# Expert weights split during selection and routing, constants loaded early, two-part row maxima, and an output copy inside the expert block

### What is the reference?

```python
mod = (_silu(L0_c) @ L0_wmod).reshape(L0_c.shape[0], 6, 1, -1)
sa, ca, ga, sb, cb, gb = (mod[:, j] for j in range(6))
ga = (2 * (ga >= 0) - 1) * jnp.maximum(jnp.abs(ga), 0.25)     # gb likewise
# x: (2, 2048, 256), 16 heads of 16
h = _layernorm(x) * (1 + ca) + sa
# Q, K, V = h @ W.T + b, split into B*H = 32 heads
_, top_idx = jax.lax.top_k(jnp.linalg.norm(Q, axis=2), 409)
scores = jnp.einsum('bud,bld->bul', Q_sel, K) * scale
out_sel = softmax(scores) @ V          # zero for the rows that are not selected
x = x + ga * (out @ Wo.T + bo)
h = _layernorm(x) * (1 + cb) + sb
probs = jax.nn.softmax(h @ router_w + router_b)               # 8 experts, top 2, gates renormalized
y = relu(h @ w1[e] + b1[e]) @ w2[e] + b2[e]                   # w1: (8,256,1024), w2: (8,1024,256)
x = x + gb * sum over the two experts of gate * y
```

### Which lines change?

- **Selection**: the sync engine loads 16 pieces of the weights (experts 0 to 3) into a ring of four, ScalarE writes the f16 high part and scales the piece in place, GpSimd subtracts. All constants of routing are loaded behind them. The weight tiles are allocated before selection; tiles of selection and attention (`lane1`, `col1`, `kt`, `prob`) are laid over the half that belongs to experts 4 to 7.
- **Routing**: only the odd tiles handle a weight piece (16 of them, experts 4 to 7); the waits for constants are gone.
- **Projection**: 4 of the 6 blocks of the modulation are computed, and they stay in one tile, so the trip through DRAM (`mod_d`) is gone.
- **Attention**: the maximum is held in two bf16 parts; the contraction has 98 rows. One reciprocal replaces two.
- **Copy**: the copy to the output is issued by the sync engine and ScalarE in the expert block, after their own waits for the scatters.

```diff
@@ project_block
-                for i in range(6):
-                    b, c = divmod(i, 3)
+                for i in range(4):
+                    b, c = divmod(i, 2)
                     wait(pe, mod_done, i - 1)
                     for k in range(KD):
-                        last = pe.matmul(..., cst["wmod"][:, k, c * 512:(c + 1) * 512], ...)
+                        last = pe.matmul(..., cst["wmod"][:, k, (c + 1) * 512:(c + 2) * 512], ...)
@@ select_block
-                sp.dma_start(io["mod_d"], cst["mod"][:, :, :]).then_inc(mod_saved, 16)
+                for i in range(WFIRST, WLAST):                       # 0, 16
+                    wait(sp, wlo_done, i - WFIRST - WR + 1)          # WR = 4
+                    sp.dma_start(raw_tile(wraw[i % WR], i), raw_of(io, i)).then_inc(w_here[i % WR], 16)
+                sp.dma_start(cst["wo"], ...).then_inc(const_here, 16)
...
+                sp.wait_ge(const_here, 16 * (5 + E))
                 sp.wait_ge(cleared, 16 * CLEARS)
@@ select_block, gpsimd, behind its constants
+                for i in range(WFIRST, WLAST):
+                    pool.wait_ge(scaled_done, i - WFIRST + 1)
+                    pool.tensor_tensor(weight_part(cst, i, 1), raw_tile(wraw[i % WR], i), weight_part(cst, i, 0), ALU.subtract).then_inc(wlo_done, 1)
+            @block.scalar
+            def _(act):
+                for i in range(WFIRST, WLAST):
+                    act.wait_ge(w_here[i % WR], 16 * ((i - WFIRST) // WR + 1))
+                    act.activation(weight_part(cst, i, 0), raw_tile(wraw[i % WR], i), ACT.Copy, scale=WSCALE).then_inc(whi_done, 1)
+                    act.wait_ge(whi_done, i - WFIRST + 1)
+                    act.activation(raw_tile(wraw[i % WR], i), raw_tile(wraw[i % WR], i), ACT.Copy, scale=WSCALE).then_inc(scaled_done, 1)
@@ attend_block
-        prob = sb("prob", [P, TPB, TOP], F32)
+        prob = half1[:, 0:2 * TPB * TOP].bitcast(F32).rearrange("p (t q) -> p t q", t=TPB)
-        kt = [sb(f"kt{i}", [P, L], BF16) for i in range(U)]
+        kt = [cst["w2"][:, E // 2 + i, 0:FB // 2, :, :].rearrange("p b a n -> p (b a n)").bitcast(BF16) for i in range(U)]
                     step(dve.tensor_copy(mpart[:, :, 0], mneg[:, :]))
-                    step(dve.tensor_tensor(mrest[:, :], mneg[:, :], mpart[:, :, 0], ALU.subtract))
-                    step(dve.tensor_copy(mpart[:, :, 1], mrest[:, :]))
-                    step(dve.tensor_tensor(mrest[:, :], mrest[:, :], mpart[:, :, 1], ALU.subtract))
-                    step(dve.tensor_copy(mpart[:, :, 2], mrest[:, :]))
+                    step(dve.tensor_tensor(mpart[:, :, 1], mneg[:, :], mpart[:, :, 0], ALU.subtract))
-                    for c0, c1, q in ((0, FULL, P), (FULL, QT, QTAIL)):
-                        dve.reciprocal(recip[0:q, c0:c1], f[0:q, c0:c1, HD]).then_inc(read_done, 1)
+                    dve.reciprocal(recip[:, :], f[:, :, HD]).then_inc(read_done, 1)
-                    pe.matmul(tile_bank(j)[:, 0:TOP], kt[u][0:KR + 3, j * P:(j + 1) * P], qt[u][0:KR + 3, 0:TOP],
+                    pe.matmul(tile_bank(j)[:, 0:TOP], kt[u][0:KR + 2, j * P:(j + 1) * P], qt[u][0:KR + 2, 0:TOP],
@@ route_block
-                sp.dma_start(wo[:, :, :], ...)      # and mod, bo, rw, rb, b1n, 8 of b2
-                    wait(sp, wlo_done, t - 3)
...
-                    sp.dma_start(dst, src).then_inc(w_here[c], 16)
+                    if c % 2:
+                        wait(sp, wlo_done[c // 2], t // 4)
...
-                pe.wait_ge(const_here, 16 * (6 + E))
-                    act.activation(wpart(e, c, 0), piece(c), ACT.Copy, scale=WSCALE).then_inc(whi_done, 1)
+                    if c % 2:
+                        act.wait_ge(w_here[c // 2], 16 * (t // 4 + 1))
+                        act.activation(part_of(t, c, 0), piece(c), ACT.Copy, scale=WSCALE).then_inc(whi_done[c // 2], 1)
-                def cut(t, c):
-                    dve.wait_ge(whi_done, t + 1)
-                    dve.scalar_tensor_tensor(out=wpart(t // 4, c, 1), in0=piece(c), scalar=WSCALE, in1=wpart(t // 4, c, 0), ...)
+                def low_part(t, c):
+                    if c % 2:
+                        dve.wait_ge(whi_done[c // 2], t // 4 + 1)
+                        dve.scalar_tensor_tensor(out=part_of(t, c, 1), in0=piece(c), scalar=WSCALE, in1=part_of(t, c, 0), ...)
@@ expert_block
+        def copy(eng, half):
+            eng.wait_ge(y_saved[0], 16 * SUB * ((TILES + 1) // 2))
+            eng.wait_ge(y_saved[1], 16 * SUB * (TILES // 2))
+            for c in range(half, COPIES, 2):
+                eng.dma_start(out[c], acc[c]).then_inc(copied[half], 16)
+            eng.wait_ge(copied[half], 16 * COPIES // 2)
-def copy_block(nc, ctx, io, cst):
```

More of the change, by code:

```diff
@@ L110, in row_of, with raw_of, raw_tile, weight_part @@
     return t.rearrange("p a d -> p (a d)")
+WCH = 1024
+PIECES = 4
+def raw_of(io, i):
+    e, c = divmod(i, PIECES)
+    if c < 2:
+        return io["w1"].rearrange("e (k p) f -> p e k f", p=P)[:, e, c, :]
+    return io["w2"].rearrange("e (s b p) n -> p e s b n", p=P, s=2)[:, e, c - 2, :, :]
+def raw_tile(a, i):
+    return a[:, :] if i % PIECES < 2 else a[:, :].rearrange("p (b n) -> p b n", n=D)
+def weight_part(cst, i, part):
+    e, c = divmod(i, PIECES)
+    if c < 2:
+        return cst["w1"][:, e, c, part, :]
+    return cst["w2"][:, e, (c - 2) * FB // 2:(c - 1) * FB // 2, part, :]
 class Chain:
@@ L363, in _ @@
                 row = lambda j: mod[:, :, j * D:(j + 1) * D]
-                dve.wait_ge(mod_done, 6)
-                dve.tensor_scalar(row(4), row(4), 1.0, None, ALU.add)
+                dve.wait_ge(mod_done, 4)
+                dve.tensor_scalar(row(2), row(2), 1.0, None, ALU.add)
                 step = Chain(dve, fixed)
-                for j in (2, 5):
+                for j in (0, 3):
                     dve.tensor_scalar(sgn[:, :, :], row(j), 0.0, 2.0, ALU.is_ge, ALU.mult)
@@ L478, in _ @@
                 pe.wait_ge(cst["rows_here"], 16)
-                for i in range(6):
-                    b, c = divmod(i, 3)
+                for i in range(4):
+                    b, c = divmod(i, 2)
                     wait(pe, mod_done, i - 1)
                     for k in range(KD):
-                        last = pe.matmul(p_mod[i % 2][:, :], cst["silub"][:, k * B + b, :], cst["wmod"][:, k, c * 512:(c + 1) * 512], start=(k == 0), stop=(k == KD - 1))
+                        last = pe.matmul(p_mod[i % 2][:, :], cst["silub"][:, k * B + b, :], cst["wmod"][:, k, (c + 1) * 512:(c + 2) * 512], start=(k == 0), stop=(k == KD - 1))
                     last.then_inc(mod_ps, 1)
@@ L526, in select_block @@
         lanef = sb("lanef", [P, TPB, N], F32)
-        lane1 = sb("lane1", [P, GN, TPB, GH, SLOT_L], F16)
-        col1 = sb("col1", [P, SLOT_C, TPB, N], F16)
+        lane1 = cst["w1"][:, E // 2:, :, :, :].rearrange("p e k a f -> p (e k a f)").rearrange("p (g t h l) -> p g t h l", g=GN, t=TPB, h=GH)
+        half2 = cst["w2"][:, E // 2:, :, :, :].rearrange("p e b a n -> p (e b a n)")
+        col1 = half2[:, 0:TPB * N * SLOT_C].rearrange("p (c t n) -> p c t n", t=TPB, n=N)
         p_id = ps("p_id", [P, GN, SLOT_C, GH], F32)
@@ L534, in select_block @@
         per_seg = TPB // SEG
-        cleared, mod_saved = sem("cleared"), sem("mod_saved")
+        cleared, spare_saved, const_here = sem("cleared"), sem("spare_saved"), sem("const_here")
+        WR = 4
+        wraw = [half2[:, 2 * (WR + i) * WCH:2 * (WR + i + 1) * WCH].bitcast(F32) for i in range(WR)]
+        w_here, whi_done, scaled_done, wlo_done = [sem(f"w_here{i}") for i in range(WR)], sem("whi_done"), sem("scaled_done"), sem("wlo_done")
+        WFIRST, WLAST = 0, E * PIECES // 2
         W, CLEARS = D, 8
@@ L544, in _ @@
                     sp.dma_start(attn[c], cst["zero"][:, 0:W].unsqueeze(1).broadcast_to([P, NT // CLEARS, W])).then_inc(cleared, 16)
-                sp.dma_start(io["mod_d"], cst["mod"][:, :, :]).then_inc(mod_saved, 16)
-                sp.dma_start(io["q3_d"][B * L * H:, :], cst["zero"][:, 0:HELD * HD // 2].bitcast(BF16)).then_inc(mod_saved, 16)
-                sp.wait_ge(mod_saved, 32)
+                sp.dma_start(io["q3_d"][B * L * H:, :], cst["zero"][:, 0:HELD * HD // 2].bitcast(BF16)).then_inc(spare_saved, 16)
+                for i in range(WFIRST, WLAST):
+                    wait(sp, wlo_done, i - WFIRST - WR + 1)
+                    sp.dma_start(raw_tile(wraw[i % WR], i), raw_of(io, i)).then_inc(w_here[i % WR], 16)
+                sp.dma_start(cst["wo"], io["Wo"].rearrange("(m p) i -> p m i", p=P)).then_inc(const_here, 16)
+                sp.dma_start(cst["bo"], io["bo"].rearrange("(a n) -> a n", a=1).broadcast_to([P, D])).then_inc(const_here, 16)
+                sp.dma_start(cst["rw"], io["router_w"].rearrange("(k p) e -> p k e", p=P)).then_inc(const_here, 16)
+                sp.dma_start(cst["rb"], io["router_b"].rearrange("(a n) -> a n", a=1).broadcast_to([P, E])).then_inc(const_here, 16)
```

(106 more changed lines are left out.)

20 lines of the change are left out of this document (6 added, 14 removed).

### Where does the old version spend its time?

One profiled execution on the slowest core, in us unless ns is written; L12 is line 12 of the kernel. 1 busy time (PEld: TensorE's weight loads), 2 busy tenths in 40 slices (PEclk: granted clock), 3 DMA queues, 4 the chain that ended last, 5 costly groups with the idle time before them and its releaser, 6 DMA issues. The chain is left out here.

```text
span 1337.3 us, 29836 instructions
## 1 busy us (share of the span) xinstructions
PE 1056.1 (79%) x7678; PEld 653.4 (49%) x7679; DVE 971.2 (73%) x2481; ACT 614.7 (46%) x1367; POOL 621.5 (46%) x648
## 2 busy tenths in 40 slices
PE   7997101399999999999736672499999999999991
PEld 4443101133333333333225550188888888888881
DVE  3766579888888888888338877667777777777770
ACT  2777000067777777777525540044444444444440
POOL 0688300444555555553328981134444444545531
PEclk9999555589999999999869875599999999999996
DMA  6244500211111111111079970012232323222325
GB/s 204 99 162 145 210 0 0 53 28 34 44 42 37 34 42 42 34 38 28 4 234 305 314 237 1 24 28 46 47 47 47 47 47 47 47 47 47 47 33 141
DMA packets 84803, 104.17 MB, mean 78 GB/s; under 512 B 17040, under 2 KB 72016, under 8 KB 84496
## 3 DMA queue, kind: packets, MB, share of 16 engines
q1 hardware_dynamic: 61616, 77.32, 18.4%
q0 software_dynamic: 21632, 23.11, 10.9%
q10 hardware_dynamic: 1504, 3.15, 0.7%
HBM read 63.30 MB, written 44.42 MB: 81 GB/s over the span
## 5 line engine op out<-in xcount | busy, mean ns | idle before, releaser
L846 DVE TENSOR_REDUCE attend_mxh<-attend_p_a 128x1 f32<-128x512 f32 x416 | 263.5, 684 | 50.3 <-PE attend_p_a L981 45.9
L920 ACT ACTIVATE attend_prob<-attend_p_b 128x409 f32<-128x409 f32 x480 | 231.7, 515 | 99.8 <-PE attend_p_b L997 94.9
L1641 ACT ACTIVATE expert_hr<-expert_p,b1t 128x256 f32<-128x256 f32 x312 | 131.0, 471 | 224.8 <-PE expert_p L1592 224.8
L1553 POOL DMA_INDIRECT acc_d<-expert_ys,expert_drop x78 | 129.8, 1665 | 208.1 <-DVE expert_ys L1673 180.1
L1606 PE MATMUL expert_p<-w,expert_hhi 128*128 x1248 | 213.9, 273 | 5.8 <-DVE expert_hlo L1698 4.6
L1592 PE MATMUL expert_p<-expert_xhi,w 128*128 128x256 f16 x1248 | 214.6, 275 | 3.6 <-DVE expert_xlo L1681 1.5
L1606 PE MATMUL expert_p<-w,expert_hlo 128*128 x624 | 170.1, 273 | 0.0
L997 PE MATMUL attend_p_b<-attend_qt,attend_kt 99*128 99x409 bf16 x480 | 164.2, 346 | 0.3 <-ACT attend_prob L920 0.3
L801 POOL DMA_INDIRECT attn_d<-attend_outs,idx x96 | 93.8, 977 | 145.9 <-DVE attend_otail L874 126.4
L981 PE MATMUL attend_p_a<-attend_kt,attend_qt 96*128 96x512 bf16 x384 | 151.0, 397 | 7.2 <-DVE attend_mxh L846 4.9
L1606 PEld LDWEIGHTS expert_p<-w,expert_hhi 128*128 128x128 f16 x1248 | 121.9, 98 | 29.3 <-issue 12.5
(11 more groups left out here) (299 smaller groups left out, 1717.4 us busy)
## 6 DMA issues: line engine op xcount, KB each, us to landing
route_wraw<-in_L_ffn_w SPq DMA_DIRECT2D x32, 512.0 KB, 5.5
q_d<-project_q SPq DMA_DIRECT2D x32, 256.0 KB, 2.1
k_d<-project_k SPq DMA_DIRECT2D x48, 128.0 KB
attend_kt<-k_d SPq DMA_DIRECT2D x32, 192.0 KB, 2.9
x<-in_L_attn_x SPq DMA_DIRECT2D x8, 512.0 KB, 10.6
attn_d<-zero SPq DMA_DIRECT2D x8, 512.0 KB, 5.7
attend_kt<-k_d SPq DMA_DIRECT2D x32, 128.0 KB, 3.0
route_ain<-attn_d SPq DMA_DIRECT2D x32, 128.0 KB, 4.9
```

Of the source, the lines that this page charges most:

```text
L846: dve.tensor_reduce(mxh[:, c, k:k + 1], chunk_bank(a)[:, :], AX, ALU.max).then_inc(a_done, 1)
L920: act.activation(prob[:, j, :], tile_bank(j)[:, 0:TOP], ACT.Exp, scale=SCALE).then_inc(prob_done, 1)
L1553: pool.indirect_dma_start(out=io["acc_d"], out_offset=bass.IndirectOffsetOnAxis(ap=drop[u][:, s:s + 1], axis=0), in_=ys[u][:, s, :], in_of ...
L1641: act.activation(hr[g % 2][:, f, :], p_1[g][:, f, :], ACT.Relu, bias=cst["b1t"][:, bass.ds(e * FB + 2 * g + f, 1)], scale=1.0 / WSCALE).th ...
```

### How long did it take before?

| what | us |
|---|---|
| median of 3 runs (lowest, highest) | 1340.1 (1339.38, 1342.72) |
| the profiled execution: its own time / its span | 1339.05 / 1337.3 |
| projection ends, first instruction of selection | 142.85 |
| last instruction of selection, first DMA issue of attention | 247.35, 248.87 |
| last issue of attention (POOL L807), first DMA issue of routing | 668.90, 674.50 |
| routing loop, its 32 tiles | about 688.9 to 799.3 |
| last scatter issued by the expert block, first issue of the copy | 1315.68, 1321.34 |
| DVE L859, L860, L861, L862 of one head, from 452.26: busy | 0.16, 0.18, 0.17, 0.27 |

### Did it help?

Run time went down by 2.5%.

The changed kernel takes 1305.48 us (median of 4 runs, 1301.92 to 1307.98) against 1339.74 us before (median of 4 runs): ratio 0.9748, 95% interval 0.9731 to 0.9765. The profiled execution took 1301.92 us with a span of 1300.2 us.

A forecast was written before the change was run, and what follows sets the result against it. It took stages to have different limits: GpSimd in the routing loop, TensorE in projection, VectorE's chain in selection and nearly in attention. Terms 14 + 11 + 3.6 + 9 + 2 - 5, about 35 us less, gave 1305 us, 8 in 10 between 1291 and 1319.

The forecast's parts named there:

- Start of routing, forecast 11 us: Start of routing: without its loads of constants, most of the 14.4 us before the first transpose goes, 11 us saved.
- Routing loop, forecast 14 us: Routing loop: even tiles lose cut, 512 KB piece and GpSimd's slowdown; sixteen tiles at 0.85 us less, 14 us saved.
- Attention, forecast 9 us: Attention: VectorE loses three small steps and a reciprocal; 0.3 us counted for each of 32 heads, 9 us saved.
- Selection, forecast 5 us of loss: Selection: GpSimd's 16 subtractions and the loads beside VectorE's chain may slow it; 5 us charged.
- Projection, forecast 3.6 us: Projection, bound by TensorE: 8 of 24 records of the modulation go, 3.6 us saved.
- the merged copy, forecast 2: Copy to the output: merging it saves 2 us of barrier.
- The strongest way to be slower: Selection's counts at half speed, routing 3.3 us a tile, attention gains nothing, weights late: about 1345 us; slower 0.02.

### Why was the prediction right?

The kernel went from 1339.74 to 1305.48 us (ratio 0.9748, 0.9731 to 0.9765). The main cause: four stages that lie one behind the other on the path each lost time, 49 us together (attention 18.5, routing loop 16.0, start of routing 11.6, projection 3.0) and the end 2.6, and selection gave 15 us back. The prediction of 1305 us summed the same stages and met the total. Two of its terms, attention and selection, were mis-sized by about 10 us in opposite directions, so part of the agreement is luck.

- **Start of routing, forecast 11 us, measured 11.6.** Before, all engines waited at the start of routing for 14 small loads, the tile's own loads were issued behind them, and the first tile was transposed 14.4 us after the first issue. With the constants loaded in selection it was 2.8 us. No one waits for them there: with the loads kept and only GpSimd's subtractions taken out, selection took 106.1 us, against 106.0 before the change.
- **Routing loop, forecast 14 us, measured 16.0 (110.4 to 94.4 us for 32 tiles).** The size was right, the reason only in part. The prediction put it down to GpSimd, whose 0.72 us adds took 1.71 us beside VectorE's 1.2 to 1.6 us cuts of the weights, and expected 2.45 us for a tile without a cut and 3.3 us for one with; two neighbouring tiles took 2.28 and 3.31 us. With the old cuts put back and no loads the loop took 108.9 us, which bears this out. But with the old loads put back and no cuts it took 103.0 us, at a DMA share of 1.02 and 339 GB/s: the transfers were a second limit, which the prediction did not price. Both had to be halved for the full gain. The Trainium skill, page "DMA: Bandwidth & Descriptors", section "Where 436 GB/s comes from", gives about 358 GB/s as the limit of one core between HBM and SBUF, as half of what two cores share. The 339 GB/s here lie below it, and no run here shows whether that limit, or the DMA engines' own time, was what bound the loop.
- **Attention, forecast 9 us, measured 18.5: the step that was sized too small.** The largest score of each query is now kept in two bf16 parts instead of three, which takes three small steps from VectorE's chain in each head. The prediction saw that this chain sits in front of six maxima that TensorE waits for, but counted only 0.3 us a head. With the maximum cut into three parts again, attention took 16.0 us longer, 0.50 us a head, out of 0.71 us by which the chain had grown, and TensorE's loads waited 25.4 us for the maxima instead of 2.3. By busy time TensorE was the fuller engine before (349 of 355 us, VectorE 300), yet most of what left VectorE's chain came through. About 15 of the 18.5 us lie in the steady heads, which repeat from run to run. The rest lies at the two ends of the stage, where the clock granted to TensorE differed too (0.83 against 1.00 in ten microseconds near the end), so the share of the chain there is open.
- **Selection, forecast 5 us of loss, measured 15.0: the other one.** The prediction looked at the long instructions and asked whether the counts of 0.75 us would slow down. They did not, at 746 ns in both kernels. What slowed were two of the shortest instructions of the loop, of 128x3 and 128x1 integers: 162 to 810 ns and 159 to 544 ns on average, 2050 ns at worst, which is nearly the length of one subtraction of GpSimd (2128 ns). Eleven of the 30 instances, those that met a subtraction, make 15.5 us of it. With the subtractions left out and loads and ScalarE's work kept, both were back at 0.16 us, selection took 106.1 us, and the kernel 1287.45 us. The Trainium skill, page "SBUF — State Buffer", section "Who interferes with whom", states that a VectorE instruction with two SBUF inputs contends with a GpSimd instruction that reads SBUF. It also leaves the form of `tensor_scalar` that writes out its accumulator, which the counts use, out of those that can take the pair of ports shared with GpSimd. Both agree with this trace: 2050 ns for the one, 746 ns unchanged for the other.
- **Projection, forecast 3.6 us, measured 3.0; the merged copy, forecast 2, measured 2.6.** TensorE was the limit at the start of projection, and 8 of 24 records of 0.45 us each went. The copy is issued 2.3 us after the last scatter's issue ends, where a barrier and a new block took 5.7 us; 0.8 us of that went again in a longer copy. These two were read from the traces and not put back alone, and the end of projection came between 139.0 and 140.0 us in five kernels with the same program up to there.

The strongest way to be slower, selection at half speed and nothing gained in attention and the loop, needed the counts to slow down, and they did not. Its numbers were off as well: the three counts of a turn, 15 times, are 33.4 us of VectorE before (37.3 with the reads of the accumulators) and not 45, and 45 us more with the gains at the start of routing, in projection and in the copy kept would have been about 1368 us, not 1345. The subtractions ended 66 us before VectorE's last instruction of selection, where the prediction had some 30.

### What carries over to other kernels?

When work moves to GpSimd beside a chain of VectorE, look for instructions of the chain that read two tiles in SBUF, however small: here each that met a subtraction of 2.1 us took 1.2 to 2.05 us instead of 0.16, so the price is the number of such meetings times what is left of GpSimd's instruction, not a share of their own time.
When a loop runs near two limits, here transfers at a DMA share of 0.97 and VectorE and GpSimd busy 0.89 and 0.90 of the time, relieving one alone gives less than half: half the cuts alone gained 7.4 us, half the loads alone 1.5, both 16.0. Measure each by putting it back alone.
Steps of 0.2 us in a dependent chain are worth counting when another engine waits behind it: three of them in 32 heads were 16 us.

### What did the runs show that I had not expected?

An integer operation on 128x3 elements took up to 2050 ns beside a GpSimd subtraction, 161 ns without.
Attention, with the same program, took between 401.6 and 407.1 us in four kernels, while its heads repeated at 11.63 us each: when a stage's length is compared, look at the clock granted at its ends too.
VectorE's normalisation in the routing loop (a `tensor_scalar` of 128x256) rose from a mean of 434 to 664 ns in the changed kernel, with the same operands; the long ones, up to 0.98 us, lie beside an operation of GpSimd for most of their time. This wasn't taken apart further.
